# The experts' second biases in layer 2: a product on TensorE, or eight multiply-adds on VectorE

## The edit

The rows of `b2` are broadcast to all 128 partitions, into the room of four attention weights that are no longer used. VectorE adds `mask[:, e] * b2[e]` for the eight experts one after the other: four behind the mask at slot 4, three at the end of slot 5, and the last one in place of the addition that wrote `u8`. The turning of the mask, its copy on ScalarE and the product with `b2` are gone.

```diff
+            sp.wait_ge(s["m_ps"], W)
+            for i, pair in enumerate(b2_pair):
+                sp.dma_start(pair, eb2[2 * i:2 * i + 2, :].rearrange("e d -> (e d)").unsqueeze(0)
+                             .to_broadcast([P, 2 * D])).then_inc(s["b2_in"], 16)
             sp.wait_ge(s["r_done"], W)
...
-                    if epilogue and k == 5:
-                        act.wait_ge(s["mt_ps"], w + 1)
-                        act.wait_ge(s["b2_ps"], w)
-                        act.copy(maskT[:, :], bank[3][0:NE, P // 2:P // 2 + P]).then_inc(s["maskT_set"], 1)
...
+            def b2_terms(tc, first, end):
+                for e in range(first, end):
+                    tc.link(dve.scalar_tensor_tensor(out=t_a[0][:, :], in0=b2_row(e), scalar=mask_n[:, e:e + 1], in1=t_a[0][:, :],
+                                                     op0=ALU.mult, op1=ALU.add))
...
                         dve.tensor_scalar(mask_n[:, :], rank[:, :], 2.0, None, ALU.is_lt).then_inc(s["mask_done"], 1)
+                        dve.wait_ge(s["mask_done"], w + 1)
+                        dve.wait_ge(s["b2_in"], 16 * (NE // 2))
+                        tc.link(dve.scalar_tensor_tensor(out=t_a[0][:, :], in0=b2_row(0), scalar=mask_n[:, 0:1], in1=u4[:, :],
+                                                         op0=ALU.mult, op1=ALU.add))
+                        b2_terms(tc, 1, LATE)
+                    if epilogue and k == 5:
+                        b2_terms(tc, LATE, NE - 1)
                     if k == NE - LATE + 2:
-                        dve.wait_ge(s["b2_ps"], w + 1)
...
-                        dve.tensor_tensor(u8[:, :], wide(4), u4[:, :], ALU.add).then_inc(s["facc"], 1)
+                        dve.scalar_tensor_tensor(out=u8[:, :], in0=b2_row(NE - 1), scalar=mask_n[:, NE - 1:NE], in1=t_a[0][:, :],
+                                                 op0=ALU.mult, op1=ALU.add).then_inc(s["facc"], 1)
...
-                    if epilogue and k == 5:
-                        pe.wait_ge(s["mask_done"], w + 1)
-                        pe.transpose(bank[3][0:NE, P // 2:P // 2 + P], mask_n[:, :], ident[:, :]).then_inc(s["mt_ps"], 1)
-                    if epilogue and k == 6:
-                        pe.wait_ge(s["maskT_set"], w + 1)
-                        pe.wait_ge(s["x3_done"], w + 1)
-                        mm(wide(4), maskT[:, :], eb2r[:, :], True, True).then_inc(s["b2_ps"], 1)
```

More of the change, by code:

```diff
@@ L63 @@
 HBLK = HID // P
+B2_LINKS = NE - 1
 EW_COLS = NE * (KB * HID + HBLK * D)
@@ L85 @@
 L1_FIRST = 4
-FIRST_LOADS, LATER_LOADS = 6, 14
+FIRST_LOADS, LATER_LOADS = 6, 13
 LATE = NE // 2
@@ L167, in gps_kernel @@
         ew_in = sb("ew_in", [P, EW_STEP])
-        eb1c = sb("eb1c", [P, NE, HBLK]); eb2r = sb("eb2r", [NE, D])
+        eb1c = sb("eb1c", [P, NE, HBLK])
         coef = sb("coef", [P, 3, W])
@@ L205, in gps_kernel, with b2_row @@
         lg = sb("lg", [P, NE]); cmp1 = sb("cmp1", [P, NE, NE]); cmp2 = sb("cmp2", [P, NE, NE]); rank = sb("rank", [P, NE])
-        mask_n = sb("mask_n", [P, NE]); mask_c = sb("mask_c", [P, NE]); maskT = sb("maskT", [NE, P])
+        mask_n = sb("mask_n", [P, NE]); mask_c = sb("mask_c", [P, NE])
         bank = [ctx.enter_context(nc.psum_tensor(f"bank{i}", [P, 512], F32)) for i in range(8)]
         xn_at, key_bank = (*t_b, u8), (3, 7)
+        b2_pair = [t[:, :, :].rearrange("p k n -> p (k n)") for t in (wk, wv, wq, wm)]
+        def b2_row(e):
+            return b2_pair[e // 2][:, e % 2 * D:(e % 2 + 1) * D]
         def half(b, n=P):
@@ L384, in _ @@
             sp.dma_start(eb1c[:, :, :], eb1).then_inc(s["later_in"], 16)
-            sp.dma_start(eb2r[:, :], eb2).then_inc(s["later_in"], 16)
             sp.wait_ge(s["weights_set"], 3)
@@ L1430, in window2 @@
                     uses = LAST_USES if last else USES
-                tc = Chain(dve, s["dve_links"], ch.n + W * L1_LINKS, LN_LINKS + 5, w)
+                tc = Chain(dve, s["dve_links"], ch.n + W * L1_LINKS, LN_LINKS + 5 + B2_LINKS, w)
                 for k in range(PIECES if epilogue else NE - LATE):
@@ L1831, in window2 @@
                         pe.wait_ge(s["x2T_set"], w + 1)
-                        pe.wait_ge(s["facc"], (NE + 1) * w + 1)
+                        pe.wait_ge(s["x3_done"], w)
                         by_rows(4, xT, wp, s["p_ps"])
@@ L1838, in window2 @@
                         pe.wait_ge(s["zn_set"], w + 1)
-                        pe.wait_ge(s["maskT_set"], w)
+                        pe.wait_ge(s["mask_done"], w)
                         for i in range(KB):
```

## What the kernel has to compute

```python
gate_scores = x @ Wg + bg                       # 8 experts
_, idx = jax.lax.top_k(gate_scores, 2)
mask = jax.nn.one_hot(idx, E).sum(axis=-2)      # [6250, 8], two ones per row
h = gelu(einsum('td,edh->teh', xf, W1) + b1)
y = einsum('teh,ehd->ted', h, W2) + b2          # b2 is [8, 256]
out = einsum('ted,te->td', y, mf)
x = x + out
```

## Baseline

| what | us |
|---|---|
| time, median of 3 (lowest to highest) | 4084.16 (4082.24 to 4084.3) |
| the profiled execution's own time | 4080.45 |
| its span in the profile | 4078.7 |
| TensorE busy, 2060 to 4020 us | 1931.21 of 1960 |
| VectorE busy, 2060 to 4020 us | 1239.69 of 1960 |
| GpSimd busy, 2060 to 4020 us | 1483.90 of 1960, 1564 instructions |
| ScalarE busy, 2060 to 4020 us | 857.37 of 1960 |

### One profiled run, no edit

The page is one execution under the profiler, slowest core; times in us unless marked ns, Lnnn a source line. Parts: engine busy times, 40 slices in busy tenths (PEclk is TensorE's granted clock), DMA queues, the critical chain, the costliest instruction groups (busy, mean ns, idle before and its releaser), DMA issues.

```text
span 4078.7 us, 90702 instructions
## 1 busy us (share of the span) xinstructions
PE 3713.4 (91%) x27261; PEld 3095.1 (76%) x27261; DVE 2676.0 (66%) x9720; ACT 1386.7 (34%) x3602; POOL 3006.4 (74%) x3162
## 2 busy tenths in 40 slices
PE   4848889888899889888989999999999999999999
PEld 3646667666666667666778888888888888888888
DVE  8846766766666766666666666666666666666664
ACT  3712222222222222122234444444444444444444
POOL 6767777777777777777767777777777777777773
PEclk9968898898988898899899999999999999999999
DMA  9775555554555455455534444444444444444442
GB/s 284 232 235 146 145 152 152 151 147 145 153 153 145 144 152 153 145 147 150 146 107 119 117 118 117 119 116 119 118 118 120 117 118 117 119 116 118 116 119 61
DMA packets 309765, 567.27 MB, mean 139 GB/s; under 512 B 65193, under 2 KB 208580, under 8 KB 309700
## 3 DMA queue, kind: packets, MB, share of 16 engines
q0 software_dynamic: 150144, 410.19, 36.2%
q1 hardware_dynamic: 159556, 156.37, 11.7%
HBM read 500.30 MB, written 66.00 MB: 139 GB/s over the span
## 4 chain that ended last, share of the span: by engine, by line
PE 60%; DMA 12%; DVE 10%; issue 7%; POOL 5%; ACT 4%; DVEq 1%; SPq 1%; POOLq 0%; ACTq 0%
PE bank L1521 59%; DMA gs<-h_d,src_row 11%; POOL gs L609 4%; DVE ss L1270 2%; PE bank L1547 2%; ACT L831 2%; ACT bank L831 1%; DVE w L1422 1%; DVE rstd L851 1%; DVE rstd L852 1%; DVE rstd L850 1%; ACT w L834 1%; DVE st L859 1%; DVEq L1270 1%; SPq L330 0%
## 5 line engine op out<-in xcount | busy, mean ns | idle before, releaser
L609 POOL DMA_INDIRECT gs<-h_d,src_row x2979 | 2848.2, 956 | 907.6 <-issue 539.0
L1521 PE MATMUL bank<-gs,ss 128*128 128x256 f32 x7028 | 1859.6, 403 | 207.1 <-DMA gs<-h_d,src_row 157.9
L1521 PEld LDWEIGHTS bank<-gs,ss 128*128 128x128 f32 x7028 | 1283.2, 196 | 587.6 <-DMA gs<-h_d,src_row 303.9
L1270 DVE TENSOR_SCALAR ss<-iw,dst_all,ew_all 128x128 f32<-128x128 f32 x3514 | 983.5, 356 | 77.3 <-PE bank L1521 60.0
L831 ACT ACTIVATE bank<-bank,eb1c 128x128 f32<-128x128 f32 x1616 | 450.3, 341 | 632.3 <-PE bank L1521 615.8
L1521 PE MATMUL bank<-experts,w 128*128 128x256 f16 x4848 | 587.9, 273 | 26.8 <-DVE w L1422 26.8
L1521 PE MATMUL bank<-w,experts 128*128 128x128 f16 x9696 | 608.7, 219 | 0.0
L1521 PEld LDWEIGHTS bank<-w,experts 128*128 128x128 f16 x9696 | 572.7, 98 | 40.4 <-issue 16.6
L1422 DVE SCALAR_TENSOR_TENSOR w<-bank,w 128x512 f16<-128x512 f32 x404 | 277.8, 688 | 467.2 <-ACT w L834 464.1
L1521 PEld LDWEIGHTS bank<-experts,w 128*128 128x128 f16 x4848 | 459.1, 98 | 90.5 <-issue 28.0
L1416 DVE SCALAR_TENSOR_TENSOR u<-bank,mask_c,u 128x256 f32<-128x256 f32 x404 | 192.5, 476 | 89.9 <-PE bank L1521 87.9
(11 more groups left out here) (301 smaller groups left out, 3428.0 us busy)
## 6 DMA issues: line engine op xcount, KB each, us to landing
gs<-h_d,src_row POOLq DMA_INDIRECT x2979, 2.8
gs<-stash_d SPq DMA_DIRECT2D x49, 384.0 KB
hself<-self_d SPq DMA_DIRECT2D x99, 128.0 KB
u<-in_x SPq DMA_DIRECT2D x98, 128.0 KB
slo<-slo_d SPq DMA_DIRECT2D x49, 192.0 KB, 4.2
ew_in<-in_eW SPq DMA_DIRECT2D x49, 168.0 KB
out<-u SPq DMA_DIRECT2D x51, 128.0 KB
h_d<-u SPq DMA_DIRECT2D x50, 128.0 KB
```

The lines of the kernel that those rows point to most:

```text
L609: pool.indirect_dma_start(gs[:, n, :], None, table[:, :], bass.IndirectOffsetOnAxis(ap=src_row[:, c:c + 1], axis=0), element_offset=P * D) ...
L1270: m = dve.tensor_scalar(ss[:, u % S_SLOTS, :], iw[:, :], dst_all[:, c], ew_all[:, c], ALU.is_equal, ALU.mult)
L1521: return pe.matmul(out_ap, lhsT, rhs, start=first, stop=last, **kw)
```

## A guess before measuring

In layer 2 TensorE looked like the bound, but GpSimd's unresting gathers needed the same 40.1 us a window. The terms -2.3 - 0.8 + 0.7 = -2.4 us gave 4081.8 us, range 4077 to 4088.

## Measured

About level: a run takes 0.19% more time than it did.

| | before | after |
|---|---|---|
| time, median of 37 runs (us) | 4083.24 | 4091.16 |
| ratio of after to before, 95% interval | | 1.0019 [1.0014, 1.0024] |
| the profiled execution's own time (us) | 4080.45 | 4089.25 |
| its span (us) | 4078.7 | 4087.5 |

What follows compares the result with a forecast made beforehand.

Steps and rivals of the forecast that it cites:

- The change does nothing for GpSimd: In layer 2's windows: the change leaves GpSimd's time as it is, 40.1 us for 32 gathers.
- the gathers' term of the sum: In layer 2: the gathers' pace, one every 1.254 us, was taken as unchanged and added nothing to the sum.
- the way to slower: In layer 2: added VectorE operations hold up GpSimd's issue, 0.2 us a window, about 4092 us; chance of slower 0.10.
- TensorE's saving would not be seen: In layer 2's 49 windows: almost none of up to 47 us saved on TensorE was expected to show.
- The bound given: On TensorE in a window: turned mask and bias product save at most 0.27 + 0.69 = 0.96 us.
- distance behind the gathers: At the end of window 48: TensorE can gain its lag behind the last gather's landing, 2.3 us.
- in the last window: In window 48, behind that distance: one more TensorE saving comes back, 0.8 us.
- the iteration after it: After the last window, where TensorE already waits on VectorE: a loss of 0.7 us.

## Looking back

### Why the prediction was wrong

It forecast no change, 4081.8 us with a range of 4077 to 4088 us; measured were 4091.16 us against 4083.24, slower by 0.19%.

**The main cause.** The added VectorE operations, `mask * b2 row + sum`, read both tensors from SBUF, and a gather that GpSimd begins while one of them runs can take 1.03 to 1.20 us to issue instead of 0.95. Two gathers of a window are hit in this way, and gathers are the pace of layer 2, so 32 of them take 40.4 us instead of 40.1, and the last one of layer 2 begins at 4031.00 us instead of 4019.46. With the same sum kept in PSUM, one operation more but one SBUF tensor each, the kernel took 4078.89 us beside 4081.86 before. With both inputs in SBUF and the output in PSUM it took 4098.05 us beside 4085.11. With the operations alone put into the kernel before it took 4095.89 us beside 4081.86. The Trainium skill, in "SBUF — State Buffer", section "Who interferes with whom", says that a VectorE instruction with two SBUF inputs contends with a GpSimd instruction that reads SBUF, through a read interface that the two share. The traces agree with that, if the gather's read is that of its row numbers, which lie in SBUF (`src_row`); which of its reads is held up, no run here shows.

**The step that failed** is "The change does nothing for GpSimd", which put the gathers' term of the sum at nothing. The operations were priced as VectorE's own time alone, 3.4 us a window against 14 us free, and that price was right: nothing of the loss in the loop is there. Their effect on GpSimd was named only as the way to slower, at 0.2 us a window, 10 us in all, about 4092 us, with a chance of 10%. It measured 0.24 us a window (1.262 less 1.254 us, times 32), 11.3 us over layer 2. So the size given for that case was nearly right, though 0.03 us for each of seven operations stood on no row and the cost falls otherwise, as 0.08 to 0.25 us on each of two gathers. It was the likely case and not the outside one, and the range left it out. The trace of before had a hint: gathers were of 942 to 1367 ns around a median of 946, so something could lengthen them. That the change stays within 2% came true all the same.

**That TensorE's saving would not be seen was right.** TensorE was busy for 1931 of 1960 us and looked like the bound, but GpSimd issued a gather every 1.254 us without any longer rest, and that gives the same 40.1 us a window. The prediction read both as 40.1 by themselves. They were not: with two of 32 gathers left out, a window of the kernel before took 39.83 us and the kernel 4074.19 us beside 4085.11. TensorE was already held to the gathers' pace, though no wait of it names them (the last section shows how). Taking the operations out of the changed kernel, with TensorE's saving left in, gave 4077.19 us beside 4081.86: 4 to 5 us and not 40. With two of 32 gathers left out, the changed kernel took 4033.86 us beside 4081.86, so by the ratios the saving is about 37 us, 0.76 us a window, once the gathers stand aside. The bound given was 0.96 us, from rows whose durations overlap their neighbours; the steps in the timeline before, 0.11 us for the turned mask (3019.09 to 3019.20) and 0.63 us for the product (3023.67 to 3024.30), come close to what was measured.

**The rest of the sum was right.** Expected were -2.3 us of distance behind the gathers, -0.8 us in the last window and +0.7 us in the iteration after it. From the last gather to the end the kernel takes 56.5 us instead of 59.2, 2.7 us less, where these three terms say 2.4. From the gate product of the iteration after the last window to the end it takes 4087.5 - 4055.53 = 31.97 us instead of 4078.7 - 4047.36 = 31.34, so 0.6 us more, where TensorE waits 1.82 us on VectorE for one expert. Adding 11.3 us for the gathers and 0.2 us ahead of layer 2 gives the 8.8 us between the profiled executions.

### What to carry to other kernels

Look for the engine that never rests by the steps between its starts, not by its busy share: GpSimd was at 76% here and set the pace, in step with a TensorE at 98%. Work moved from one engine to another is to be priced at a third one too: here VectorE had room, and the loss arose on GpSimd. Where GpSimd issues gathers without pause, give VectorE's long multiply-adds at most one tensor from SBUF, the other from PSUM. That is no full guard: a `tensor_scalar` with one input and its output in SBUF lengthened gathers here too.

### What the runs showed of the hardware

- A gather is held up by the two-input operation that runs when it begins, and until that operation ends. In the changed kernel the gather that began at 3019.47 us came 0.22 us after the start of the first added operation, which ended at 3019.73; the gather ended at 3020.55, 0.82 us later. The next gather, at 3020.85, began only 0.05 us after the start of another such operation and took its plain 0.94 us. It is the same in all windows: 96 gathers began 0.11 to 0.28 us after the start of an added operation, and every one ended 0.81 to 0.83 us after that operation's end; 96 began at most 0.06 us after a start, and every one took 0.94 or 0.95. Added operations that began 0.3 us or later into a gather add nothing to this. So a gather pays the rest of one of them, which is why seven operations of 0.48 us cost 0.3 us in a window and not more. The Trainium skill, in the same section of "SBUF — State Buffer", infers that `tensor_tensor` leaves the generation of a DMA's descriptors alone; for `scalar_tensor_tensor` beside indirect DMAs these runs show 0.08 to 0.25 us for each gather that is hit.
- Two inputs in SBUF are not the only case. With two gathers left out of the kernel before, 38 gathers began 0.15 to 0.19 us after VectorE's last operation of the norm, a `tensor_scalar` on 128x256 fp32 from SBUF to SBUF with one tensor input, and took 1.04 to 1.08 us. The norm's statistics, which read one tensor of the same size, lengthened none (14 gathers in the changed kernel with two gathers left out, at most 0.96 us).
- The other direction is there too, and by it the gathers most likely held TensorE in the kernel before. That last operation of the norm takes 0.41 us. Where it began 0.42 to 0.65 us after the start of a gather, in all kernels together 163 times, it ended 1.06 to 1.07 us after that start, so it took up to 0.64 us. First the kernel before, where this happened at 0.42 us in 42 of 50 windows, then the kernel before with two gathers left out:

```profile
3045.02 0.95 POOL L609 DMA_INDIRECT gs<-h_d,src_row  x1 [0.30 <-PE bank L1521]
3045.44 0.64 DVE L868 TENSOR_SCALAR u<-u,mv,rstd 128x256 f32<-128x256 f32 x1
```

```profile
3045.19 0.41 DVE L868 TENSOR_SCALAR u<-u,mv,rstd 128x256 f32<-128x256 f32 x1
3045.35 1.07 POOL L609 DMA_INDIRECT gs<-h_d,src_row  x1 [0.30 <-issue]
```

It took 613 ns on average in the kernel before, 434 in the changed one, and 428 in the kernel before with fewer gathers, and TensorE's waits on VectorE were 26.8, 17.0 and 16.2 us. The likely reading is that a TensorE that ran ahead of the gathers brought this operation earlier into a gather, and then waited longer for VectorE, which kept the two in step. That is read from these traces; no run took the operation away.
